# Moving the idle-answer products of a two-expert feed-forward from TensorE to GpSimd, in a one-core attention and FFN kernel

## The chip, the cores and the metric

The program runs on one NeuronCore of a Trainium2 chip. The metric is the device time of one execution in microseconds (us). TensorE is called PE here, VectorE DVE, ScalarE ACT, GpSimd POOL and SyncE SP; SP issues nearly all transfers. A lower time is better.

## The reference, cut to what matters

Sixteen batches of 112 tokens with 256 features go through cross attention (16 heads, 375 context rows), a feed-forward network with one shared and two routed experts, a masked attention over the same context, and an int8 product. Only the middle layer matters here:

```python
x = x + xattn(layernorm(x), ctx)                      # 16 heads
# the feed-forward of layer 0, 1024 hidden, experts 1 and 2:
top1   = argmax(softmax(xf @ gate_w.T))
masked = xf[None] * one_hot(top1).T[:, :, None]       # a token is zero for the other expert
h      = relu(einsum('end,edh->enh', masked, w1) + b1[:, None, :])
out    = (einsum('enh,ehd->end', h, w2) + b2[:, None, :]).sum(axis=0)
x = x + out + relu(xf @ sw1 + sb1) @ sw2 + sb2
x = x + masked_attention(layernorm(x), ctx)
x = x + int8_product(layernorm(x))
```

A token that is not sent to expert e still gets that expert's answer to a zero row, `relu(b1[e]) @ w2[e] + b2[e]`. The kernel calls this the idle answer of e; it is the same for all tokens and is added as a bias.

## The kernel before

The 16 batches run through the first attention in a loop, one batch after another; PE makes projections, scores and mixed values, and DVE, ACT and POOL share the rest. During the loop, `finish_attention`, `find_place` and `scatter` give each token a row in the DRAM tensor `routed`, so that rows of one expert stand together.

The feed-forward runs in nine segments s = 0 to 8: two of the shared expert, five slots of routed rows (s = 2 to 6, `FIRST_SLOT` = 2), two of the shared expert. Each works on 448 columns, in eight steps m = 0 to 7, one block of 128 hidden units each. Below, (s,m) names a step. In a step PE does `up(s,m)` (6 matmuls of 448 columns, split in high and low parts), then what the conditions in the loop add, then `down` of two steps earlier (6 matmuls). ACT makes the relu, DVE the low part `hid_lo`, which `down` waits for.

Around these steps stand moves whose step is fixed by hand:

- `turn_rows(s+1)` turns the rows of the next slot, loaded by SP's `load_rows` into `rows_in`, on PE into PSUM; ACT (`rows_out`) and DVE (`rows_rest`) make `xs_hi` and `xs_lo` of it, and `xs_ready` releases `up(s+1,0)`. It stands at step 6 of s = 1 and at step 3 of the slots. `split_shared` makes the same two operands for a shared segment.
- `turn_y(s-1)` turns the answer of the last segment back, into `MISC_BANK` (bank 7) and a bank of that segment. Its step is given by `turn_y_stage`. It waits until `xs_ready` of the next slot, because `MISC_BANK` is shared. ACT copies a slot's answer to `y_rows` one step later, and SP's `store_rows` writes it to DRAM.
- The experts' weights arrive in pieces of 1 MB in two buffers, `stage[0]` and `stage[1]`. `SPLIT_AT` says in which steps ACT (`piece_hi`) and DVE (`piece_lo`, one step later) split the halves of a piece. Piece 0 and 1 of `EXPERT_PIECE` are up and down weights of expert 1, piece 2 and 3 those of expert 2. `weights_split` counts finished pieces; a piece may be loaded when the one before the last is split.
- In (2,3) `idle_answers` makes the idle answers on PE, 32 matmuls on the split weights; DVE copies them to `idle_row`, 8 small matmuls in (2,5) turn them, and DVE's `expert_biases` follows in (2,6).
- At (0,5) PE turns the last two batches' tokens and counts the chosen ones; DVE makes them in step 4 of `finish_attention`.
- In s = 8 DVE's `norm3_merge(0)` adds the routed answers, which POOL gathers from DRAM after all `store_rows`. It stands in (8,2). SP loads context for the last attention (`load_ring`) between `store_rows(3)` and `store_rows(4)`, and the last two early buffers after `norm3_merge(1)`.

The main line of an engine's queue is strict: an instruction that waits holds everything behind it. SP's queue around the change is `load_piece(EXPERT_PIECE+2)`, `load_rows(0)` (waits for the scatters), `load_piece(EXPERT_PIECE+3)`, `load_rows(1)`.

## Time and profile before

| what | us |
|---|---|
| runs of the kernel | 961.36, 962.01, 964.01 (median 962.01) |
| the profiled execution, its own time | 964.01 |
| its span in the trace | 962.2 |
| first attention, until the last score product | 0 to 664 |
| feed-forward on PE | 665 to 873 |
| second attention, int8 product, output | 873 to 962 |
| PE busy | 905.1 |
| granted clock, mean | 0.982 |

The trace shows instructions with start and length, the chain of waits that ended last, and for each idle time what ended it. A clock of 1.00 is TensorE's upper level (2.4 GHz), 0.50 the lower (1.2 GHz). The rows themselves stand in their own section.

### The profile page before, as it was taken

Reading aid. Unit: us, or ns where it says so; the run is one execution under the profiler, and the core shown is the slowest. Engines: PE = TensorE matmul, PEld = TensorE weight load, DVE = VectorE, ACT = ScalarE, POOL = GpSimd, SP = SyncE. Lnnn points to the kernel's source line nnn. Section 1 sums busy time; section 2 is a strip of 40 time slices with the busy share of each in tenths; the row PEclk is TensorE's granted clock in tenths of the full one; section 3 lists DMA queues with packets and bytes.
Section 4 is the critical chain, followed back from the end, with each engine's and each line's share of the span. In section 5 each row is a group of like instructions: output and inputs, shape, how many; then the busy total and the mean of one; then the engine's idle time right before and its main releaser. Section 6 shows DMA issues by size and latency. Waiting matters only on the chain.

```text
span 962.2 us, 19821 instructions
## 1 busy us (share of the span) xinstructions
PE 905.1 (94%) x6730; PEld 796.0 (83%) x6730; DVE 623.5 (65%) x1634; ACT 525.8 (55%) x1258; POOL 269.6 (28%) x337
## 2 busy tenths in 40 slices
PE   5889999999999999999999999998989999989964
PEld 4778888898888988889888898887878999976643
DVE  6766666767657676576765767665644666337777
ACT  4656565555655556556565565644742554546633
POOL 1223333333433334233342333423100000042214
PEclk9999999999999999999999999999999999999995
DMA  9230000000000000000000000001540332435502
GB/s 288 100 101 17 2 18 5 21 16 5 21 0 21 16 5 21 0 21 16 5 21 0 21 16 5 5 1 59 152 147 20 117 116 84 138 104 165 155 3 77
DMA packets 29460, 50.57 MB, mean 53 GB/s; under 512 B 2480, under 2 KB 24080, under 8 KB 27648
## 3 DMA queue, kind: packets, MB, share of 16 engines
q1 hardware_dynamic: 27888, 46.42, 15.6%
q0 software_dynamic: 1536, 3.67, 1.3%
q8 instruction: 22, 0.36, 0.2%
q14 instruction: 14, 0.11, 0.0%
HBM read 41.83 MB, written 8.26 MB: 52 GB/s over the span
## 4 chain that ended last, share of the span: by engine, by line
PE 86%; DVE 6%; SPq 2%; ACT 2%; issue 2%; DMA 2%; POOL 0%; DVEq 0%; ACTq 0%; POOLq 0%
PE bank L1648 27%; PE bank L1677 9%; PE bank L1696 9%; PE bank L1662 8%; PE bank L1841 8%; PE bank L1861 7%; PE bank L1630 6%; PE bank L1717 5%; PE bank L1950 2%; PE bank L1968 1%; SPq L578 1%; DMA answers<-y_rows 1%; PE bank L1609 1%; DVE norm_stats L1022 1%; PE bank L1811 1%
## 5 line engine op out<-in xcount | busy, mean ns | idle before, releaser
L663 POOL TENSOR_TENSOR probs<-probs,row_rcp 112x375 f32<-112x375 f32 x256 | 202.4, 813 | 417.1 <-DVE row_rcp L1117 416.5
L783 ACT ACTIVATE probs<-bank,neg_max 112x375 f32<-112x375 f32 x256 | 144.4, 570 | 69.0 <-DVE neg_max L1111 68.9
L1677 PE MATMUL bank<-ident,probs 112*125 112x112 f32 x768 | 129.2, 278 | 2.6 <-DVE probs_t L1122 2.6
L1677 PEld LDWEIGHTS bank<-ident,probs 112*125 112x125 f32 x768 | 113.8, 188 | 18.8 <-issue 4.0
L1111 DVE TENSOR_REDUCE neg_max<-bank 112x1 f32<-112x375 f32 x256 | 123.3, 540 | 7.6 <-PE bank L1662 7.5
L1122 DVE COPY probs_t<-bank 125x336 f32<-125x336 f32 x128 | 64.7, 506 | 70.6 <-PE bank L1677 67.7
L755 ACT ACTIVATE k_parts<-bank 128x376 fp32r<-128x376 f32 x128 | 62.1, 485 | 70.2 <-PE bank L1648 70.0
L1648 PE MATMUL bank<-ctx_hi,wk_hi 128*128 128x376 f32 x256 | 97.4, 381 | 2.0 <-DVE k_parts L1102 1.8
L1696 PE MATMUL bank<-probs_t,v 125*64 125x112 f32 x1536 | 88.9, 266 | 0.6 <-ACT probs_t L771 0.6
L1696 PEld LDWEIGHTS bank<-probs_t,v 125*64 125x64 f32 x1536 | 75.0, 138 | 17.0 <-issue 16.9
L758 ACT ACTIVATE v<-bank 125x512 f32<-125x512 f32 x96 | 57.4, 598 | 57.2 <-PE bank L1648 57.2
L1102 DVE TENSOR_TENSOR k_parts<-bank,k_parts 128x376 fp32r<-128x376 f32 x128 | 69.9, 547 | 28.2 <-ACT k_parts L755 27.9
L1648 PE MATMUL bank<-ctx_lo,wk_hi 128*128 128x376 f32 x256 | 85.9, 336 | 0.0
L1648 PE MATMUL bank<-ctx_hi,wk_lo 128*128 128x376 f32 x256 | 85.4, 334 | 0.0
L1648 PE MATMUL bank<-wv_hi,ctx_hi 128*125 128x512 f32 x192 | 83.5, 435 | 0.0
L1662 PE MATMUL bank<-k_parts,q_parts 64*112 64x376 f32 x768 | 82.7, 347 | 0.0
L1648 PE MATMUL bank<-wv_hi,ctx_lo 128*125 128x512 f32 x192 | 75.8, 395 | 0.0
L1648 PE MATMUL bank<-wv_lo,ctx_hi 128*125 128x512 f32 x192 | 75.6, 394 | 0.0
L1662 PEld LDWEIGHTS bank<-k_parts,q_parts 64*112 64x112 f32 x768 | 61.5, 172 | 12.7 <-issue 7.9
L1411 DVE TENSOR_TENSOR hid_lo<-hid,hid_hi 128x448 fp32r<-128x448 f32 x72 | 44.9, 624 | 36.4 <-ACT hid_hi L914 34.8
L1630 PE MATMUL bank<-xn_t,wq_sb 128*128 (+1 forms) x512 | 64.4, 280 | 3.1 <-DVE x_all L1134 2.6
L912 ACT ACTIVATE hid<-bank,b_col 128x448 f32<-128x448 f32 x48 | 30.5, 635 | 66.2 <-PE bank L1841 59.2
(208 smaller groups left out, 1912.9 us busy)
## 6 DMA issues: line engine op xcount, KB each, us to landing
stage<-in_ffn_up SPq DMA_DIRECT2D x6, 1024.0 KB, 5.1
stage<-in_ffn_down SPq DMA_DIRECT2D x6, 1024.0 KB, 6.9
ctx_raw<-in_ctx_t SPq DMA_DIRECT2D x16, 375.0 KB, 3.4
ring_late<-in_ctx_t SPq DMA_DIRECT2D x10, 375.0 KB, 10.7
ring_late<-in_ctx_n SPq DMA_DIRECT2D x10, 375.0 KB
routed<-xn SPq DMA_DIRECT2D x1, 2240.0 KB, 9.5
rows_in<-routed SPq DMA_DIRECT2D x5, 448.0 KB, 5.8
answers<-y_rows SPq DMA_DIRECT2D x10, 224.0 KB, 3.0
```

The source lines that it names most:

```text
L663: eng.tensor_tensor(probs[s][:, :], probs[s][:, :], row_rcp[:, s:s + 1].broadcast_to([S, C]), ALU.mult).then_inc(probs_ready, 1)
L783: eng.activation(probs[r][:, :], SCORE_BANKS[i][0:S, 0:C], ACT.Exp, bias=neg_max[:, r:r + 1], accum_out=row_sum[:, r:r + 1]).then_inc(exp_ ...
L1102: eng.tensor_tensor(k_parts[cf][:, 1, k - K_UNIT, :], bank[k % 2][:, 0:CP], k_parts[cf][:, 0, k - K_UNIT, :].bitcast(F32), ALU.subtract) \
L1111: eng.tensor_reduce(neg_max[:, r:r + 1], SCORE_BANKS[k][0:S, 0:C], AX.X, ALU.max, negate=True) \
L1122: eng.tensor_copy(probs_t[i][:, :, :], turn_bank(i, project)[0:CJ, 0:JT * S] .rearrange("p (j s) -> p j s", j=JT)).then_inc(probs_t_ready[ ...
L1630: m = eng.matmul(bank[0][:, p * S:(p + 1) * S], wq_sb[:, kt, col:col + P], xn_t[:, kt, bf, :], start=(kt == 0), stop=(kt == KT - 1))
L1648: m = eng.matmul(dest, wp, ap, start=(n == 0), stop=(n == 3 * KT - 1))
L1662: m = eng.matmul(SCORE_BANKS[2 * p + e][0:S, 0:CP], q_parts[c][heads[e], a, 2 * v + p, :], k_parts[c][heads[e], b, 2 * v + p, :], start=(i ...
L1677: t = eng.transpose(turn_bank(i, project)[0:CJ, j * S:(j + 1) * S], probs[QUAD * v + i][:, j * CJ:(j + 1) * CJ], ident[0:S, 0:S])
L1696: m = eng.matmul(HEADS_BANK[DH * e:DH * e + DH, (s // 2) * S:(s // 2 + 1) * S], v_sb[c][:, j, s * DH:(s + 1) * DH], probs_t[2 * p + e][:, ...
L1841: mm = eng.matmul(bank[n % 3][:, 0:GT], wp, ap, start=(i == 0), stop=(i == 3 * KT - 1))
L1861: mm = eng.matmul(down_banks(s)[k][:, 0:GT], wp, ap, start=(m == 0 and i == 0), stop=(m == MT - 1 and i == 2))
```

## The change

The idle answers are no longer made on PE. POOL's new `idle_sum(e)` multiplies the down weights of expert e in place, in their `stage` buffer, by relu(b1[e]), once they are split, and adds the eight blocks up in three halving additions; the sum over partitions is left to four one-column matmuls in (2,7). A buffer may be loaded again only after its sum, so SP waits for `idle_summed` before two loads. `load_piece(EXPERT_PIECE+3)` moves ahead of `load_rows(0)`.

With it move: the splits of the experts' pieces (later), the turning and counting of the last tokens (step 5 to 4) and their places (DVE step 6 to 5), `split_shared(1)` (from before the segments into (0,7)), `turn_y` (step 6 to 5 in s = 2 to 6, step 3 to 5 in s = 7), `expert_biases` ((2,6) to (2,7)), `norm3_merge(0)` ((8,2) to (8,0)) with its statistics, and the wait for `b2_ready` (from `down(3,0)` to `turn_rows(4)`). SP no longer waits for `y_merged` before the last early context loads.

```diff
-        for n, i in ((5, 0), (7, 1), (10, 2), (13, 3)):
+        for s0, m0, i in ((0, 6, 0), (1, 0, 1), (1, 3, 2), (2, 1, 3)):
...
-            if s + 1 == FIRST_SLOT or s == NS - 1:
-                return 4
-            return 3 if s == NS - 2 else 6
+            return 4 if s + 1 == FIRST_SLOT or s == NS - 1 else 5
...
+                if i == EXPERT_PIECE + 3:
+                    eng.wait_ge(idle_summed, 1)
                 eng.dma_start(place, src).then_inc(half_loaded[i] if i < FFN_PIECE else stage_loaded[i % 2], 16)
...
             load_piece(EXPERT_PIECE + 2)
+            load_piece(EXPERT_PIECE + 3)
...
                 eng.wait_ge(weights_split, p)
+                if i == 0:
+                    eng.wait_ge(idle_summed, 2)
...
             load_rows(0)
-            load_piece(EXPERT_PIECE + 3)
             load_rows(1)
...
-            eng.wait_ge(y_merged, 2)
             for t in range(2 + len(ring_late), B):
                 load_ring(t)
...
+            def idle_sum(e):
+
+                if e == 0:
+                    eng.wait_ge(small_loaded, 16 * SMALL_LOADS)
+                    eng.tensor_scalar(idle_hid[:, :, :], b1_col[:, 1:3, :], 0.0, None, ALU.max).then_inc(idle_step, 1)
+                i = EXPERT_PIECE + 2 * e + 1
+                eng.wait_ge(weights_split, i + 1)
+                w = PIECES[i][3]
+                eng.wait_ge(idle_step, 3 * e + 1)
+                eng.tensor_tensor(w, w, idle_hid[:, e, :].rearrange("p (m a) -> p m a", a=1).broadcast_to([P, MT, D]),
+                                  ALU.mult).then_inc(idle_step, 1)
+                eng.wait_ge(idle_step, 3 * e + 2)
+                eng.tensor_tensor(w[:, 0:4, :], w[:, 0:4, :], w[:, 4:8, :], ALU.add).then_inc(idle_step, 1)
+                eng.wait_ge(idle_step, 3 * e + 3)
+                eng.tensor_tensor(w[:, 0:2, :], w[:, 0:2, :], w[:, 2:4, :], ALU.add).then_inc(idle_step, 1)
+                eng.wait_ge(idle_step, 3 * e + 4)
+                eng.tensor_tensor(idle_part[e][:, :], w[:, 0, :], w[:, 1, :], ALU.add).then_inc(idle_summed, 1)
...
-            split_shared(1)
...
+                if n == 7:
+                    split_shared(1)
...
-                        if m == 5:
+                        if m == 4:
                             for j in range(2):
                                 turn_tokens(1, B - 2 + j, bank[6][:, KT * S * j:KT * S * (j + 1)], xn[1 - j])
...
-                    if s == FIRST_SLOT and m == 3:
-                        idle_answers()
-                    if s == FIRST_SLOT and m == 5:
-                        eng.wait_ge(idle_step, 4)
-                        for a in range(2 * KT):
-                            o = eng.matmul(IDLE_BANK[:, a:a + 1], idle_row[:, a * P:(a + 1) * P], ones[0:2, 0:1],
-                                           start=True, stop=True)
+                    if s == FIRST_SLOT and m == 7:
+                        y_rows_free(s - 1)
+                        eng.wait_ge(idle_summed, 2)
+                        for e in range(2):
+                            for k in range(KT):
+                                o = eng.matmul(MISC_BANK[:, e * KT + k:e * KT + k + 1], idle_part[e][:, k * P:(k + 1) * P],
+                                               ones[:, 0:1], start=True, stop=True)
...
+                        if m == 0:
+                            norm3_merge(0)
+                        if m == 1:
+                            norm3_stats(0)
                         if m == 2:
-                            norm3_merge(0)
-                            norm3_stats(0)
+                            norm3_moments(0)
+                            norm3_ops(0, 0, 3)
```

SP's queue, from the up weights of expert 2 to the first read of `which`. Before:

```order
L495 DMA stage<-in_ffn_up 128x2048 [waits weights_split]
L551 DMA rows_in<-routed 112x4x256 [waits scattered]
L495 DMA stage<-in_ffn_down 128x2048 [waits weights_split]
L551 DMA rows_in<-routed 112x4x256
L588 TENSOR_LOAD which [waits which_ready]
```

After:

```order
L493 DMA stage<-in_ffn_up 128x2048 [waits weights_split]
L493 DMA stage<-in_ffn_down 128x2048 [waits idle_summed,weights_split]
L550 DMA rows_in<-routed 112x4x256 [waits scattered]
L550 DMA rows_in<-routed 112x4x256
L588 TENSOR_LOAD which [waits which_ready]
```

Both loads of rows now stand behind the load of the down weights, which waits for POOL's first sum.

PE, around the last tokens in s = 0; `bank1` is `up(0,4)`, `bank2` is `up(0,5)`, `bank3<-hid_hi2` begins `down(0,2)`, `bank3<-hid_hi0` begins `down(0,3)`. Before:

```order
L1841 MATMUL bank1<-xs_hi0,up_lo0 128x448
L1861 MATMUL bank3<-hid_hi2,down_hi0 128x448 [waits hid_ready]
...
L1841 MATMUL bank2<-xs_hi0,up_lo0 128x448
L1609 MATMUL bank6<-ident,xn1 128x112 [waits xn_ready1]
L1609 MATMUL bank6<-ident,xn0 128x112 [waits xn_ready1]
L1907 MATMUL bank7<-chosen,upto 112x1 [waits sum_ready,chosen_ready,x_added]
L1861 MATMUL bank3<-hid_hi0,down_hi0 128x448 [waits hid_ready]
```

After:

```order
L1859 MATMUL bank1<-xs_hi0,up_lo0 128x448
L1625 MATMUL bank6<-ident,xn1 128x112 [waits xn_ready1]
L1625 MATMUL bank6<-ident,xn0 128x112 [waits xn_ready1]
L1910 MATMUL bank7<-chosen,upto 112x1 [waits sum_ready,chosen_ready,x_added]
L1877 MATMUL bank3<-hid_hi2,down_hi0 128x448 [waits hid_ready]
...
L1859 MATMUL bank2<-xs_hi0,up_lo0 128x448
```

The two waits now stand ahead of `down(0,2)` and `up(0,5)`, right behind `up(0,4)`.

DVE, from the place of the last tokens to the first split half of the experts' weights. Before:

```order
L1314 TENSOR_TENSOR place<-offset,rank 112x2 [waits rank_ready]
L1009 TENSOR_TENSOR up_lo1<-stage0,up_hi1 128x1024 [waits weights_hi]
L1411 TENSOR_TENSOR hid_lo1<-hid1,hid_hi1 128x448 [waits relu_ready]
L1009 TENSOR_TENSOR up_lo1<-stage0,up_hi1 128x1024 [waits weights_hi]
L1411 TENSOR_TENSOR hid_lo2<-hid0,hid_hi2 128x448 [waits relu_ready]
```

After:

```order
L1328 TENSOR_TENSOR place<-offset,rank 112x2 [waits rank_ready]
L1427 TENSOR_TENSOR hid_lo0<-hid0,hid_hi0 128x448 [waits relu_ready]
L1427 TENSOR_TENSOR hid_lo1<-hid1,hid_hi1 128x448 [waits relu_ready]
L1162 CAST xs_hi1<-xn_t 128x896
L1164 TENSOR_TENSOR xs_lo1<-xn_t,xs_hi1 128x896 [waits xs_step]
L1030 TENSOR_TENSOR up_lo1<-stage0,up_hi1 128x1024 [waits weights_hi]
```

The operands of `up(1,0)` are now made behind `hid_lo` of (0,7), and each split half comes one step later.

## Rows read from the trace of the kernel before

**Rows 1.** The page: busy time by engine, and the chain that ended last
```profile
PE 905.1 (94%) x6730; PEld 796.0 (83%) x6730; DVE 623.5 (65%) x1634; ACT 525.8 (55%) x1258; POOL 269.6 (28%) x337
...
PE 86%; DVE 6%; SPq 2%; ACT 2%; issue 2%; DMA 2%; POOL 0%; DVEq 0%; ACTq 0%; POOLq 0%
```

**Rows 2.** Chain of waits, 640 to 840: start, length, engine and line
```profile
674.87 1.22 PE bank L1841 x6
...
703.92 0.96 PE bank L1823 x8
...
711.44 1.80 PE bank L1841 x6
713.24 2.24 PE bank L1861 x6
715.48 1.43 PE bank L1841 x6
...
721.77 3.74 PE bank L1889 x32
...
731.16 0.98 PE bank L1924 x8
...
752.25 1.22 PE bank L1841 x6
...
755.90 0.87 PE bank L1811 x8
```

**Rows 3.** Timeline of DVE, 664 to 722: start, length, line, out<-in, [idle before]
```profile
677.32 0.63 DVE L1411 TENSOR_TENSOR hid_lo<-hid,hid_hi 128x448 fp32r<-128x448 f32 x1 [0.76 <-ACT hid_hi L914]
677.86 0.73 DVE L1083 TENSOR_SCALAR xn<-x_all,norm_moments,norm_bits 112x256 f32<-112x256 f32 x2
...
679.50 0.17 DVE L1300 TENSOR_SCALAR chosen<-gate_sum 112x2 bf16<-112x2 f32 x1
...
693.83 0.62 DVE L1411 TENSOR_TENSOR hid_lo<-hid,hid_hi 128x448 fp32r<-128x448 f32 x1 [0.67 <-ACT hid_hi L914]
```

**Rows 4.** Timeline of DVE, 820 to 878
```profile
838.47 0.63 DVE L1411 TENSOR_TENSOR hid_lo<-hid,hid_hi 128x448 fp32r<-128x448 f32 x1 [1.81 <-ACT hid_hi L914]
...
839.67 1.09 DVE L1143 TENSOR_TENSOR xs_lo<-xn_t,xs_hi 128x896 fp32r<-128x896 f32 x1
...
858.80 1.23 DVE L1379 TENSOR_TENSOR x_all<-x_all,rows_in 112x1024 f32<-112x1024 f32 x1 [7.54 <-DMA rows_in<-answers,place]
```

**Rows 5.** Groups of instructions of POOL: form, count, busy us, mean ns
```profile
L663 POOL TENSOR_TENSOR probs<-probs,row_rcp 112x375 f32<-112x375 f32 x256 | 202.4, 813 | 417.1 <-DVE row_rcp L1117 416.5
...
L650 POOL TENSOR_TENSOR x_all<-x_all,bo_row 112x256 f32 x13 | 9.7, 743 | 0.0
...
L725 POOL TENSOR_TENSOR ring_late<-ring_late,x_biased 112x512 f32<-112x512 f32 x2 | 2.5, 1264 | 1.3 <-DVE ring_late L1577 1.3
```

**Rows 6.** DMA issues, 710.7 to 715: the rows issued behind a piece, us to landing
```profile
rows_in<-routed SPq DMA_DIRECT2D x1, 448.0 KB, 5.8
```

**Rows 7.** Waits, 664 to 722: who waited for whom, us, times, longest
```profile
PE bank L1841 <- DVE xs_lo L1357: 2.9, 1, 2.9
```

**Rows 8.** Timeline of DVE, 622 to 627, one small operation
```profile
622.59 2.67 DVE L1042 TENSOR_TENSOR norm_term<-norm_bits 112x1 f32<-112x1 f32 x1
```

**Rows 9.** Timeline of POOL, 620 to 630, the same place
```profile
622.88 2.35 POOL L663 TENSOR_TENSOR probs<-probs,row_rcp 112x375 f32<-112x375 f32 x3
```

**Rows 10.** Timeline of DVE, 744 to 768: operands of the next slot
```profile
753.85 1.15 DVE L1357 TENSOR_TENSOR xs_lo<-bank,xs_hi 128x448 fp32r<-128x448 f32 x2
```

**Rows 11.** Timeline of PE, 820 to 940: the stall in the last segment
```profile
862.04 0.47 PE L1861 MATMUL bank<-hid_hi,down_hi 128*128 128x448 f32 x1 [4.47 <-DVE hid_lo L1411]
```

**Rows 12.** Chain of waits, 815 to 962: first product of the second attention
```profile
873.21 1.27 PE bank L1950 x4
```

**Rows 13.** Gathers issued 852 to 857.2, no other transfer under way
```profile
DMA to landing us min/median/max: 2.6/2.6/2.7
```

**Rows 14.** Gathers issued 869 to 875, beside context loads
```profile
DMA to landing us min/median/max: 4.4/5.5/5.8
```

More of the change, by code:

```diff
@@ L385, in down_banks @@
             return (bank[3], bank[4]) if s % 2 == 0 else (bank[5], bank[6])
-        MISC_BANK, IDLE_BANK = bank[7], bank[6]
+        MISC_BANK = bank[7]
         def energy_bank(t):
@@ L925, in _ @@
                         piece_hi(i, h)
-                    if s == 0 and m == 6:
+                    if s == 0 and m == 5:
                         for j in range(2):
@@ L1878, in turn_group @@
                     t.then_inc(xn_turned[2], 1)
-            def idle_answers():
-                eng.wait_ge(idle_step, 3)
-                eng.wait_ge(weights_split, EXPERT_PIECE + 4)
-                eng.wait_ge(y_ready, KT * FIRST_SLOT)
-                for e, w in ((0, FIRST_W), (1, SECOND_W)):
-                    for m in range(MT):
-                        for i, t in enumerate((down_hi[w], down_lo[w])):
-                            o = eng.matmul(IDLE_BANK[0:2, e * D:(e + 1) * D], idle_pair[:, e, m, :], t[:, m, :],
-                                           start=(m == 0 and i == 0), stop=(m == MT - 1 and i == 1))
-                o.then_inc(idle_ready, 1)
             for s in range(NS):
```

39 lines of the change are left out of this document (14 added, 25 removed).

## Prediction, written before the changed kernel was run

> **What bounds the kernel now.** I read the page first: PE is busy for 905 of 962 us and holds 86% of the chain that ended last [rows 1]. Then I read the chain through the feed-forward, since every edit lies there: PE line after PE line, 1.22 us for each group of six matmuls [rows 2]. So a matmul removed there is worth its length, and a wait that PE meets there costs its length. PE waits noticeably at two places only. One is `up(2,0)`, which waits 2.9 us for the operands of slot 0 [rows 7]. The other is `down(8,3)`, 4.47 us, because DVE stands in `norm3_merge(0)`, which itself waits 7.54 us for the gathered answers [rows 4, 11]. After such a gap the clock is low for a while: the groups after the first gap took 1.80, 2.24 and 1.43 us in place of 1.22, a loss of 1.8 us [rows 2]. The reader should see that POOL is idle in this stretch but that SP, whose queue POOL now holds up, is not free.
>
> **The gain.** The 32 products take 3.74 us and the 8 that turn them 0.98 us [rows 2], on the path. The four new one-column matmuls cost about half of those 0.98 us; with the change of operands around them I put 0.6 us. Net: -4.1 us.
>
> **Segment 0.** PE now waits for the tokens right behind `up(0,4)`, at 674.87 + 1.22 = 676.09 [rows 2]. DVE makes them at 677.86 and the choice by 679.67 [rows 3], since it does so behind `hid_lo` of (0,4), which follows `up(0,4)`. The counts therefore run at 679.8 as before, but `down(0,2)` and `up(0,5)`, 2.43 us, are still to do: +2.4. The places come no earlier, so the scatters gain nothing. Next, `up(1,0)` needs `split_shared(1)`, now behind `hid_lo` of (0,7). Such a split ends at 839.67 + 1.09 = 840.76, 2.29 after its `hid_lo` began at 838.47 [rows 4]; that `hid_lo` begins 1.23 after its `up` ends (677.32 against 676.09). So operands are ready 3.5 us after `up(0,7)`, and PE has 1.22 us of `down(0,5)` to cover it: +2.3. Together +4.7: `up(1,0)` moves from 686.5 to 691.2.
>
> **The rows of slot 0.** `load_rows(0)` now stands behind a load that waits for POOL's first sum. That sum starts when DVE has split the down weights of expert 1, in (1,2): `hid_lo` there began at 693.83 [rows 3], now 698.5, and the split half ends 1.8 later, at 700.3. POOL's prices are not in the trace for 2048 elements. Its additions of 256 and 512 elements took 0.74 and 1.26 us, so about 2.04 ns an element and 0.22 us more; one with a broadcast operand took 0.81 for 375, or 1.58 ns [rows 5]. The product is then between 3.5 and 4.4 us, I take 3.9; the additions of 1024, 512 and 256 are 2.3, 1.3 and 0.7. The sum is 8.2 us, plus 1.2 for DVE operations that get in between (below): 709.7. The down weights go out, the rows behind them; rows issued 0.4 us behind such a piece landed 5.8 us after their issue [rows 6], with other rows behind 6.5 in all: 716.2. PE began this turn at 703.9 after a short wait for another tile [rows 2]; it came there at 703.2 and would now come at 707.9. So it stalls about 8 us, and turns 12.3 late.
>
> From there to `up(2,0)` at 711.44 it was 7.5 us. DVE split a weight half of 1.2 us ahead of the operands; it has moved away, and ACT's copy is then what they wait for (-0.8), and the low clock, paid before after `up(2,0)`, is paid ahead of it (+1.8, taken off behind it). Net at this place: +11.5.
>
> **Segment 2.** POOL's second sum starts when expert 2's down weights are split, 11.4 us after `up(2,0)` began (`up(2,3)` ends at 8.5, then 2.9). It is done 8.2 to 10 us later, at about 20, when PE reaches (2,7), so the new wait there is near nothing (-1 to +1). The price is elsewhere. A tiny DVE operation on two SBUF operands, 0.16 us long elsewhere, lasted 2.67 us and ended with POOL's three products at 625.2 [rows 8, 9]: DVE waited for POOL to end. There are eleven such places, one for each round of the loop. `hid_lo` too has two SBUF operands, and here it would meet 3.9 us and then 2.3 us. `hid_lo` of (2,4) is due 13.4 us after `up(2,0)`; it would end at about 16.4 to 18.7, the operands of slot 1 1.1 us later, and `turn_y` in (2,5), which waits for them since `MISC_BANK` is shared, stands ready at 14.1. A stall of 3.4 to 5.7 us, I take 5.0; without this blocking 0.4. A gap of that size is followed by the low clock: +1.8. Together +6.8.
>
> The Trainium skill, "SBUF — State Buffer", section "Who interferes with whom", states that a DVE instruction with two SBUF inputs and a GpSimd instruction that reads SBUF exclude each other for a whole instruction, whichever came first. By this rule the blocking holds for `hid_lo` as for the tiny operation, and DVE delays POOL in turn. The 2.67 us agree. [...]
>
> **Segments 3 to 5.** In (3,4) DVE splits a weight half and then makes the operands of the next slot, which end at 753.85 + 1.15 = 755.0 [rows 10]. `turn_y` stood at 755.90 and is now ahead of `down(3,3)` and `up(3,6)`, at 753.5 (`up(3,5)` ran from 752.25 [rows 2]). It waits 1.57 us, in each of three slots: +4.7. A gap of this size gives no low clock in my sum.
>
> Up to the end of the slots: -4.1 + 11.5 + 6.8 + 4.7 = +18.9 (the 4.7 us of segment 0 are within the 11.5).
>
> **The last segment.** Before, gathers landed at 858.80, `norm3_merge(0)` and its statistics followed, PE resumed at 862.04 and the first product of the second attention began at 873.21 [rows 4, 11, 12]: 14.4 us after the landing. Now DVE waits in (8,0), and PE stops at `down(8,1)`. From the landing to PE's resumption it is 1.9 us (the statistics come later), but two steps and `turn_y` more are left, 5.7 us: 18.8 us, so +4.4. The landing itself comes relatively earlier: answers of slot 3 are copied one step earlier, and SP's context loads and the last store, a chain set by the transfers, begin 2.4 us earlier. On the other side two pairs of context loads no longer wait for the merge and lie beside the gathers: a gather then takes 5.5 us to land and not 2.6 [rows 13, 14]: +2.5 (0 to 3). Sum: +4.5. The stall grows to about 9 us; its low clock was there before. The second attention starts that much later and is otherwise unchanged: no PE wait there is on a context load.
>
> **Sum.** 18.9 + 4.5 = +23.4 us. Against the profiled execution (964.01, its span 962.2 and 1.8 around it) 987.4; that run was 2.0 above the median of 962.01. For the median I forecast 985.
>
> **Rivals.**
> (1) POOL and DVE do not block each other on large operations. For it: `hid_lo` has never met POOL in this trace. Then the first sum is 1.2 us shorter and segment 2 costs 0.4: 985.4 - 7.6 = 978. Chance 0.20.
> (2) More low clock. PE would be idle for 2.2 us behind `up(0,4)` and for 0.8 more before the counts, and for 2.3 at (1,0); a gap of 2.9 us was followed by it. Each costs 1.8 and moves all later: 987 to 990. DVE starved through two POOL operations belongs here, +2. Chance 0.20.
> (3) The delays hide one another more than I add: PE, arriving late, finds the second sum, gathers and operands ready, and the landing is not slowed. Without 2.5 for the gathers and with the product at 3.5 us, and half of segment 2: 970 to 976. Chance 0.11.
> (4) Not slower. The mechanism is SP's queue: if POOL's first sum ended within 1.2 us of 700.3, rows would land before 707.9 and the stall would vanish, with it the delay of slot 0; if further the gathers landed as fast relative to POOL and SP, by the time DVE reaches the merge, the old 4.47 us and their low clock, 6.3 us, would go too. Then -4.1 - 0.8 - 6.3 + 4.7 + 4.7 + 0.4 = -1.4: 961. Against it: the shortest price from the rows is 7.7 us, six times the point from which it decides. Chance 0.03.
> The sum as I made it, 981 to 987: 0.46.
>
> **How the numbers follow.** Forecast 985. The range takes in rival 1 and most of 2, and the lower half of 3 is left out with the rest: 974 to 991. Less than 0.3% (2.9 us) can hardly be told from no change here. Faster by more 0.02, within it 0.02, slower 0.96.
>
> **What would show it.** In the changed profile: an idle of PE near 676 and one of 2.3 us ahead of `up(1,0)`; POOL with four operations of falling length from about 700; PE idle some 8 us ahead of the row turn with `rows_in` landing about 716; `hid_lo` of (2,4) far over 0.63 us; three waits of 1.6 us of `turn_y` on `xs_lo`; and a wait near 9 us in the last segment for the gathered rows. Wrong it would be if the rows landed before 708, if `hid_lo` kept its 0.63 us beside POOL, or if PE's last stall shrank.

## The result, and the profile after

| | before | changed |
|---|---|---|
| median of the runs beside each other, us | 963.01 | 992.78 |
| runs, us | 961.36 to 967.44 | 989.83 to 995.98 |
| ratio, 95% interval | | 1.0299 (1.027 to 1.0327) |
| the profiled execution, its span | 964.01, 962.2 | 991.05, 989.3 |
| first product of the feed-forward, start | 665.74 | 664.01 |
| F, feed-forward on PE (below) | 207.5 | 236.4 |
| from there to the end of the span | 89.0 | 88.9 |

The change costs 3.0%, some 29 us; the forecast was 985, its range ended at 991. **F** is the measure of everything that follows: from the start of the first `up` matmul to the end of the last `down` matmul in the timeline of PE. It grew by 28.9 us, and what stands behind it took as long as before. The part ahead of it is left out of F: in the 19 profiles of this study the feed-forward begins anywhere from 663.4 to 670.7, with nearly the same instructions ahead of it, and this spread of some 7 us is more than most edits below are worth.

The page of the changed kernel, busy time and the chain that ended last, beside [rows 1]:

```profile
PE 909.7 (92%) x6698; PEld 797.9 (81%) x6698; DVE 633.6 (64%) x1630; ACT 525.2 (53%) x1258; POOL 283.3 (29%) x346
...
PE 84%; DVE 8%; ACT 3%; DMA 2%; issue 2%; POOL 1%; SPq 0%; DVEq 0%; POOLq 0%; ACTq 0%
```

PE has 32 instructions fewer and is busy 4.6 us longer; the largest single part of that is more work at the lower clock level, 3.6 us of it in the feed-forward (the last column of the table below). The shares hide what happened: DVE's part of the chain rose by only 2 points. So one goes to the chain of waits, here from `up(0,4)` on (start, length, what):

```profile
673.12 1.23 PE bank L1859 x6
...
676.11 0.42 DVE xn L1104
...
676.58 1.00 PE bank L1625 x4
...
678.63 2.45 PE bank L1877 x6
681.08 2.24 PE bank L1859 x6
683.32 1.34 PE bank L1877 x6
...
689.73 0.62 DVE hid_lo L1427
690.35 0.55 DVE xs_hi L1162
...
690.93 1.10 DVE xs_lo L1164
...
692.07 1.50 PE bank L1859 x6
...
702.17 3.61 POOL stage L694
...
710.86 6.14 DMA rows_in<-routed
...
717.04 1.31 PE bank L1841 x8
```

The wait for the tokens is there, and three groups behind it took 2.45, 2.24 and 1.34 us in place of 1.22: the lower clock level, a loss of 2.4 us. The wait at `up(1,0)` follows, then POOL's sum, the load of the rows behind it, and the turn of the rows. What DVE did beside the first sum (timeline: start, length, line, operation):

```profile
702.32 3.48 DVE L1339 TENSOR_SCALAR which<-second 128x3 int32<-128x3 f32 x1
705.71 0.15 DVE L1340 TENSOR_SCALAR first<-second 128x3 f32<-128x3 f32 x1
705.90 3.72 DVE L1343 TENSOR_SCALAR b_part<-b_col,first 128x8 f32<-128x8 f32 x3
```

and beside the second, where `hid_hi` usually takes 0.39 us and `hid_lo` 0.63:

```profile
738.07 2.91 DVE L1425 CAST hid_hi<-hid 128x448 fp32r<-128x448 f32 x1 [1.02 <-ACT hid L933]
741.01 2.64 DVE L1427 TENSOR_TENSOR hid_lo<-hid,hid_hi 128x448 fp32r<-128x448 f32 x1
```

POOL's four operations of the second sum. The first two end at 740.7 and 743.2, and DVE's two operations end 0.3 and 0.5 us behind them, which is less than what each takes alone (0.39 and 0.63):

```profile
737.12 3.60 POOL L694 TENSOR_TENSOR stage<-stage,idle_hid 128x2048 f32<-128x2048 f32 x1 [26.73 <-DVE down_lo L1030]
740.81 2.37 POOL L697 TENSOR_TENSOR stage<-stage 128x1024 f32<-128x1024 f32 x1
743.25 1.53 POOL L699 TENSOR_TENSOR stage<-stage 128x512 f32<-128x512 f32 x1
744.86 0.76 POOL L701 TENSOR_TENSOR idle_part<-stage 128x256 f32<-128x256 f32 x1
```

The view of waits, PE's rows alone (us in total, times, longest), 664 to 722:

```profile
PE bank L1841 <- DMA rows_in<-routed: 3.2, 1, 3.2
...
PE bank L1827 <- DVE which L1339: 2.4, 1, 2.4
PE bank L1859 <- DVE xs_lo L1164: 2.4, 1, 2.4
PE bank L1625 <- DVE xn L1104: 2.2, 1, 2.2
...
PE bank L1877 <- DVE hid_lo L1427: 1.8, 1, 1.8
```

The same view, 722 to 870, with the four waits of `turn_y` (5.0 and three of 1.6) and the one in (2,7):

```profile
PE bank L1827 <- DVE xs_lo L1373: 9.7, 4, 5.0
...
PE bank L1927 <- DVE x_all L1382: 0.6, 1, 0.6
```

And 865 to 910, the last segment, where [rows 11] had 4.47 us:

```profile
PE bank L1877 <- DVE hid_lo L1427: 8.2, 1, 8.2
```

Set from the start of the feed-forward, against the same place before: `up(1,0)` is 7.5 us late, the turn of the rows 14.8, `up(7,0)`, the first product behind the slots, 23.8, the last `down` 28.9.

### The profile page after: what moved, and what is told of

Read it like the earlier page. It is cut to its first block, busy times and chain, and to the rows that moved or that the text cites. A ratio compares the mean times of both kernels' runs of the same rounds, so it can differ in the third digit from the quotient of the medians.

```text
span 989.3 us, 19767 instructions
## 1 busy us (share of the span) xinstructions
PE 909.7 (92%) x6698; PEld 797.9 (81%) x6698; DVE 633.6 (64%) x1630; ACT 525.2 (53%) x1258; POOL 283.3 (29%) x346
## 4 chain that ended last, share of the span: by engine, by line
PE 84%; DVE 8%; ACT 3%; DMA 2%; issue 2%; POOL 1%; SPq 0%; DVEq 0%; POOLq 0%; ACTq 0%
PE bank L1664 26%; PE bank L1693 9%; PE bank L1712 8%; PE bank L1678 8%; PE bank L1859 7%; PE bank L1877 7%; PE bank L1646 6%; PE bank L1733 5%; PE bank L1953 2%; PE bank L1971 1%; PE bank L1827 1%; PE bank L1625 1%; DVE hid_lo L1427 1%; DMA answers<-y_rows 1%; DMA rows_in<-routed 1%
## 5 line engine op out<-in xcount | busy, mean ns | idle before, releaser
L933 ACT ACTIVATE hid<-bank,b_col 128x448 f32<-128x448 f32 x48 | 30.5, 635 | 94.3 <-PE bank L1859 79.0
L1427 DVE TENSOR_TENSOR hid_lo<-hid,hid_hi 128x448 fp32r<-128x448 f32 x72 | 47.3, 657 | 46.7 <-ACT hid_hi L935 45.3
```

## The experiments

All but `store_early`, `half_in_wait` and `few_products` are edits of the changed kernel. The clock column is the **loss** by the lower level: over all `up` and `down` matmuls that take more than 0.24 us from start to start, what they take above the usual 0.2035. PE's waits are the sum of its idle times inside F. F, the waits and the clock loss come from one profiled execution of each kernel, the ratio from several executions.

| run | ratio to before (95%) | F | PE's waits | clock loss |
|---|---|---|---|---|
| before | 1 | 207.5 | 8.8 | 5.0 |
| changed | 1.0299 (1.027 to 1.0327) | 236.4 | 33.0 | 8.6 |
| changed_again | 1.0323 (1.0293 to 1.0353) | 237.5 | 31.0 | 11.2 |
| no_second_sum | 1.0234 (1.0187 to 1.028) | 232.7 | 27.7 | 10.2 |
| writes_only | 1.0234 (1.02 to 1.0268) | 229.8 | 29.1 | 8.2 |
| no_sums | 1.0173 (1.0128 to 1.0217) | 222.8 | 23.7 | 6.6 |
| rows_first | 1.028 (1.0224 to 1.0335) | 236.0 | 30.5 | 10.3 |
| tokens_back | 1.0298 (1.0266 to 1.033) | 230.9 | 30.7 | 6.4 |
| split_back | 1.0271 (1.0215 to 1.0326) | 236.3 | 30.5 | 10.7 |
| turn_y_back | 1.029 (1.0255 to 1.0325) | 233.3 | 27.9 | 11.2 |
| merge_back | 1.0285 (1.0253 to 1.0317) | 234.0 | 27.6 | 11.9 |
| context_late | 1.0269 (1.0229 to 1.0309) | 233.1 | 30.1 | 9.5 |
| moves_back | 1.0081 (1.0051 to 1.0112) | 213.3 | 16.2 | 6.1 |
| moves_back_no_sums | 0.9932 (0.9905 to 0.9959) | 204.0 | 8.9 | 4.4 |
| small_steps | 0.9999 (0.9968 to 1.003) | 210.2 | 13.7 | 5.9 |
| small_store | 0.9983 (0.996 to 1.0005) | 206.0 | 11.2 | 3.6 |
| few_products | 0.9949 (0.9927 to 0.997) | 203.6 | 8.3 | 4.9 |
| store_early | 0.9952 (0.9929 to 0.9975) | 201.4 | 4.3 | 3.3 |
| half_in_wait | 0.9905 (0.9874 to 0.9936) | 197.9 | 2.5 | 1.8 |

The 28.9 us of the changed kernel are 24.2 of waits and 3.6 of clock loss in the `up` and `down` matmuls. The idle-answer products take 3.8 less; the other small products of PE take 2.5 more, as some of them too ran at the lower level; the remaining 2.4 lie in the `up` and `down` matmuls, at the edges of the waits and in stretches where a group takes 1.24 us in place of 1.22.

Where the clock falls differs from execution to execution, so a single edit is judged by the stretch of F in which it stands, against both profiles of the changed kernel (`changed`, then `changed_again`), and only the large ones by the ratio. By the ratio alone none of the six edits that undo one move (`rows_first` to `context_late`) can be told from `changed`: their intervals overlap its own.

### Do POOL's sums hold DVE?

`no_second_sum` writes zeros in place of the second sum (and `no_sums` in place of both):

```diff
+                if e == 1:
+                    eng.memset(idle_part[e][:, :], 0.0).then_inc(idle_summed, 1)
+                    return
```

> The changed kernel, with POOL's second sum replaced by writing zeros to its result, so the idle answer of expert 2 is left out. Theory A (POOL's two longest operations hold DVE's operations for their whole length, and PE pays by the 5.0 us wait of turn_y in (2,5) and 1.8 us of low clock behind it): hid_hi and hid_lo near (2,4) go back from 2.91 and 2.64 us to about 0.4 and 0.63, turn_y does not wait, and the time falls by 6 to 7 us, to about 986. Rival B (the hold costs nothing that DVE would not have waited for anyway, because operands of slot 1 are late for another reason, such as the splits that were put one step later): turn_y still waits 3 us or more and the time falls by under 1.5 us.

Theory A. From `up(2,0)` to the last `down` it took 168.8 us and not 175.0 or 173.6: -6.2 or -4.8. PE's wait for `turn_y` is 0.5 us, and DVE has its usual lengths at the same place, in its timeline:

```profile
741.94 0.39 DVE L1428 CAST hid_hi<-hid 128x448 fp32r<-128x448 f32 x1 [1.03 <-ACT hid L936]
742.37 0.62 DVE L1430 TENSOR_TENSOR hid_lo<-hid,hid_hi 128x448 fp32r<-128x448 f32 x1
```

> The changed kernel with both POOL sums replaced by writing zeros, so both idle answers are left out. Theory A: beyond the run without the second sum, the rows of slot 0 are issued about 8 us earlier, PE's 3.2 us wait for them, its 2.4 us wait for the choice of experts (DVE which) and its 1.8 us wait for hid_lo go, and most of the low clock behind them: 7 to 10 us more, in all 13 to 17 us below the changed kernel, about 977. Rival C (the rows are late because the load of the down weights of expert 2 stands ahead of them on SP's queue, whatever POOL does): they land at most 3 us earlier, and the time falls by under 3 us beyond the run without the second sum.

Theory A again: F fell by 13.6 us in all. Some of it is chance: this profile has no low clock behind the tokens, ahead of POOL's first sum, so `up(1,0)` came 2.4 us earlier than in `changed`. Counted from there it is 11.2 us. Rival C is excluded: against the last run F is 10 us shorter, 7.7 of them behind `up(1,0)`, and the rows landed 44.1 us after the start of the feed-forward and not 54.7, with the load still ahead of them. One thing was not in either theory: PE does not turn the rows at once but waits 1.9 us, until DVE has added up the shared answer (`x_all`), because `turn_rows` writes to `MISC_BANK`, where that answer stands.

`writes_only` keeps POOL as busy there, but with operations that read nothing:

```diff
+                if e == 1:
+                    for k in range(4):
+                        eng.wait_ge(idle_step, 4 + k)
+                        eng.memset(w, 0.0).then_inc(idle_step, 1)
...
```

> The changed kernel, with POOL's second sum replaced by four operations that only write (zeros over the 2048 elements of the buffer), then zeros to its result, so expert 2's idle answer is left out. Theory A (what holds DVE is POOL reading the on-chip memory): DVE's hid_hi and hid_lo beside them keep 0.39 and 0.63 us, turn_y in (2,5) waits under 1 us, the time is that of the run without the second sum, about 987. Rival (any POOL operation on the on-chip memory holds DVE for its length): hid_hi or hid_lo there last as long as one write, well over 1 us, and turn_y waits over 2 us.

The timeline of POOL in this run:

```profile
738.25 7.69 POOL L696 MEMSET stage<- 128x2048 f32 x4 [27.60 <-DVE down_lo L1037]
```

and that of DVE:

```profile
739.22 1.08 DVE L1432 CAST hid_hi<-hid 128x448 fp32r<-128x448 f32 x1 [1.03 <-ACT hid L940]
740.34 0.62 DVE L1434 TENSOR_TENSOR hid_lo<-hid,hid_hi 128x448 fp32r<-128x448 f32 x1
740.88 1.15 DVE L1380 TENSOR_TENSOR xs_lo<-bank,xs_hi 128x448 fp32r<-128x448 f32 x2
```

`hid_lo`, with two operands from SBUF, kept 0.62 us beside a write, where it took 2.64 beside a read. `hid_hi`, a cast with one operand, took 1.08 once and ended about with the first of the four writes (738.25 + 1.92 = 740.17); that is 0.7 us more than usual, and PE's wait for `turn_y` came to 1.1 us, 0.1 above the limit set for theory A. So reads are what holds the two-operand form; for the cast, one row hints at the writes too. F from `up(2,0)` on was 168.6 us, as in `no_second_sum`.

The Trainium skill, "SBUF — State Buffer", section "Who interferes with whom", makes this very difference: two SBUF inputs on DVE collide with GpSimd's reads, not with its writes, while `cast` and `tensor_scalar` may run in modes that take the whole shared port pair. The traces agree: 2.64 and 0.62 us for `hid_lo`, 3.48 for `which`, 2.91 and 1.08 for the cast.

### Is it the order of the loads?

```diff
-            load_piece(EXPERT_PIECE + 3)
             def load_rows(k):
...
             load_rows(1)
+            load_piece(EXPERT_PIECE + 3)
```

> The changed kernel with both loads of routed rows ahead of the load of expert 2's down weights on SP's queue. Theory D (the rows are only one of three waits in that place; PE would stand at the choice of experts, 2.4 us, and at hid_lo, 1.8 us, anyway, since POOL holds DVE): only the 3.2 us wait and perhaps 1.8 us of low clock go: 3 to 5 us below the changed kernel, about 988.5. Rival E (as predicted, the rows are the whole delay of about 8 us in this place): 8 to 10 us, about 984. Rival F (expert 2's down weights, now behind the rows, make a new wait in slot 1): under 2 us.

F was 236.0, 0.4 below `changed` and 1.5 below `changed_again`, which had the same low clock ahead of this place. Rival F has the number, not the mechanism: there is no new wait in slot 1. The rows were there, but PE met the next late thing, by the view of waits, 664 to 728:

```profile
PE bank L1827 <- DVE which L1339: 2.5, 1, 2.5
...
PE bank L1841 <- issue: 1.8, 1, 1.8
```

The second row is the wait for `x_all`, which DVE, held by POOL until 717.2, finished at 722.4, and PE turned at 722.47. Of the 7.3 us that PE lost here in the changed kernel (2.4 + 1.8 + 3.2) the rows' own share is 0.4 to 1.5. Theory D names the right cause and gives it more than twice its size; E falls.

### What does each move cost?

```diff
-                        if m == 4:
+                        if m == 5:
                             for j in range(2):
                                 turn_tokens(1, B - 2 + j, bank[6][:, KT * S * j:KT * S * (j + 1)], xn[1 - j])
...
```

> The changed kernel with the turning and counting of the last tokens back at step 5 of segment 0 and their places at DVE's step 6. Theory A: PE's waits of 2.2 and 0.5 us behind up(0,4) go, and with them the low clock of the next three groups (2.4 us): 4 to 5 us below the changed kernel, about 988. Rival B (the wait in segment 0 is hidden later, since PE then only waits longer for the rows of slot 0, whose landing is set by POOL and SP): the POOL sum starts as late as before and the time falls by under 1.5 us. The low clock is lost in (0,2) to (0,4) only if a gap of 2.7 us is what lowers it; if it stays, the gap was not its cause.

`up(1,0)` came 4.8 us earlier (23.3 after the start of the feed-forward and not 28.1), 3.3 of it were left at `up(2,0)`, since this time the gap at `up(1,0)` was followed by 1.4 us of low clock, and F fell by 5.5. The ratio does not show it: 1.0298, as for `changed`. The profiled execution began its feed-forward 5.8 us later than that of `changed`, which hides the gain there; whether the other executions did the same is not shown. Theory A by this one trace, not by the ratio.

```diff
             probs_out(4 * B - 1, 1, False)
+            split_shared(1)
...
-                if n == 7:
-                    split_shared(1)
```

> The changed kernel with split_shared(1) back ahead of the segments. Theory A: PE's wait of 2.4 us at up(1,0) goes, all of it reaches the end since everything later hangs on PE: 2 to 3 us below the changed kernel, about 990. Rival B (DVE and POOL set slot 0 and the delay is hidden there): 0 to 0.7 us. Rival C (the operation of 2.3 us then stands at the end of the first attention and delays the segments by as much): 0.

The 2.4 us at `up(1,0)` were gone, `up(2,0)` came 0.9 us earlier than in `changed` and 3.4 earlier than in `changed_again`. At the end PE waited 8.7 us for the gathers in place of 8.2 and 7.9. F was 236.3, lower by 0 or by 1.1. It lies between A and B, and the ratio's interval holds both.

```diff
-            return 4 if s + 1 == FIRST_SLOT or s == NS - 1 else 5
+            if s + 1 == FIRST_SLOT or s == NS - 1:
+                return 4
+            return 6 if FIRST_SLOT < s < FIRST_SLOT + SLOTS - 1 else 5
```

> The changed kernel with turn_y of the segments 3 to 5 back at step 6. Theory A: three waits of 1.6 us go, and part of the 1 us by which groups between them took 1.24 in place of 1.22 us: 4.7 to 6 us below the changed kernel, about 987.5. Rival B (what PE waits for is only met one step later, or the gathers at the end, whose start hangs on the last answers' copies, take the gain back): under 2.5 us.

The three waits are gone. From the turn in segment 2 to the last `down` it took 149.7 us and not 155.6 or 154.2: -5.9 or -4.5. Theory A.

```diff
-                        if m == 0:
+                        if m == 2:
                             norm3_merge(0)
-                        if m == 1:
                             norm3_stats(0)
-                        if m == 2:
+                        if m == 3:
                             norm3_moments(0)
...
```

> The changed kernel with norm3_merge(0) back at (8,2). Theory A (DVE stands in the merge from (8,0) on, PE stops two steps earlier and has these steps left when the rows land): 4 to 6 us below the changed kernel, about 988. Rival B (the landing of the gathered answers sets the end wherever the merge stands, since the merge's chain behind it is the same length): under 1 us.

The same stretch took 150.8 us: -4.8 or -3.4, the first within theory A, the second a little under it and far above rival B. PE's last wait is 4.3 us, about that of [rows 11].

```diff
+            eng.wait_ge(y_merged, 2)
             for t in range(2 + len(ring_late), B):
                 load_ring(t)
```

> The changed kernel with SP again waiting for the merge before its last early context loads. Theory A (these loads lie beside the gathers and slow them): the gathers' landing falls from 5.1 us to about 2.6, the last stall of PE from 8.2 to 5.7 us, and the stretch from the first product of the feed-forward to its last falls by 2.5 us. Rival (the loads end before the gathers, or what slows them is the store of the last answers itself): landing still over 4.5 us and under 0.7 us of change.

The landing of the last gather that the merge needs, in the chain of `changed`:

```profile
875.19 5.08 DMA rows_in<-answers,place
```

and in the chain of `context_late`:

```profile
874.87 2.64 DMA rows_in<-answers,place
```

PE waited 5.9 us and not 8.2, and the stretch fell by 2.8 or 1.4. Theory A, since the landing and the wait fell as expected; against `changed_again` the gain is smaller than the 2.5 expected.

### Do the parts add up?

> The changed kernel with every move undone that it makes beside the sums: tokens and places, split_shared(1), turn_y in segments 3 to 5, norm3_merge(0), the order of the rows and expert 2's down weights, and SP's wait before the last context loads. What is left are POOL's two sums, the splits of weights one step later, and the 4.1 us that PE saves. Theory A (the costs add up as in the single runs: tokens 5.5, split 2, turn_y 5.3, merge 4.8, rows 1 to 2, context 2.5): about 20 us below the changed kernel in the feed-forward, 971 to 975, still slower than before since the sums cost over 11 us and PE gains 4. Rival (they cover one another, or uncover other waits): 978 or more.

(All six edits above together.) F fell by 23.0 us. The single edits, each against `changed`, sum to 5.5 + 0 + 5.9 + 4.8 + 2.8 + 0.4 = 19.4. Together they take off some 4 us more. The surplus lies between `up(1,0)` and `up(2,0)`: `moves_back` took 3.1 us less there than `changed`, while `tokens_back` and `split_back` took 1.5 and 1.7 more, each with some 1.5 us of low clock behind a gap that it had left. So the edits do not cover one another. The time, 970.4 us, is just under the range of theory A. What is left over before is 5.9 us. `turn_y` of segments 2, 6 and 7 stands where the changed kernel has it, so this rest is not that of the sums alone.

> The kernel moves_back with both POOL sums replaced by writing zeros, so both idle answers are left out. Theory A (what is left of the loss there are POOL's holds of DVE and the low clock behind them; the later splits of weights cost nothing): the waits of 2.5, 1.8 and 5.0 us go and the feed-forward, first up product to last down product, takes what it took before less the products, 207.5 - 4.1 = 203.4 us. Rival (the splits one step later cost by themselves): 205 us or more, with PE waits for weights or operands that the kernel before did not have.

204.0, nearer to 203.4 than to 205: theory A by the number. The waits are not those of the kernel before, though. PE waits 1.9 us for `x_all` at the turn of the rows (0.7 before), 0.4 in (2,5) and 0.6 in (2,7), 2.2 us that are new; against them stand 0.8 us less at `up(2,0)` and 1.3 less at the last stall. So what is left of the moves costs 0.6 us on balance, and what the later splits cost by themselves is not shown. The difference between these two kernels, 9.3 us, is what POOL's sums cost by themselves, with `turn_y` of segment 2 in step 5, against 3.5 to 3.8 us saved on PE. How much of it would go with that `turn_y` back in step 6 was not tried.

> The kernel before, with 2 of the 32 idle products on PE and the other 30 left out, so the idle answers are wrong in value. It measures the most that the change can win on PE. If PE sets the end here, 30/32 of 3.74 us go, 3.5 us: 959.5. If other work (the operands of slot 1, rows, the last gathers) would hold PE anyway: 0 to 1.5 us.

```diff
-                    for m in range(MT):
-                        for i, t in enumerate((down_hi[w], down_lo[w])):
-                            o = eng.matmul(IDLE_BANK[0:2, e * D:(e + 1) * D], idle_pair[:, e, m, :], t[:, m, :],
-                                           start=(m == 0 and i == 0), stop=(m == MT - 1 and i == 1))
+                    o = eng.matmul(IDLE_BANK[0:2, e * D:(e + 1) * D], idle_pair[:, e, 0, :], down_hi[w][:, 0, :],
+                                   start=True, stop=True)
```

F fell by 3.8 us: 3.3 of them are there by `up(7,0)`, where 3.5 were expected, and 0.5 come of a shorter last wait (3.97 us in place of 4.47). PE's products are worth about their length.

### Is it the length of one operation or of all?

`small_steps` is `moves_back` with the sums cut up:

```diff
-                eng.tensor_tensor(w, w, idle_hid[:, e, :].rearrange("p (m a) -> p m a", a=1).broadcast_to([P, MT, D]),
-                                  ALU.mult).then_inc(idle_step, 1)
...
+                for m in range(MT):
+                    eng.tensor_tensor(w[:, m, :], w[:, m, :], idle_hid[:, e, m:m + 1].broadcast_to([P, D]),
+                                      ALU.mult).then_inc(idle_step, 1)
...
```

> The kernel moves_back with each POOL sum in 15 operations of 256 elements (8 products, 7 additions) instead of 4 of 2048 to 256: the same arithmetic, in all about 10 us instead of 8.2. Theory A (DVE is held for the rest of one POOL operation at a time, and gets in between two): hid_hi and hid_lo beside a sum last at most 1.4 us each in place of 2.6 to 2.9, PE's 5.0 us wait for turn_y falls to 1 to 2.5 us and its 2.5 and 1.8 us in segment 1 to under 1.5 in all: 5 to 8 us below moves_back, about 964. Rival (DVE does not get in between POOL's operations, so only the total length counts): the wait of 5.0 us grows to 6 or 7 and the time rises by 2 us, to about 972.

Theory A in its mechanism, not in its time: DVE gets in between two of POOL's operations. The longest of DVE's operations on large tiles near the first sum was 1.76 us, near the second 1.04, and the wait for `turn_y` fell from 5.0 to 0.8 us. But the mixing has a price for both. POOL's timeline of the first sum:

```profile
698.18 4.62 POOL L699 TENSOR_TENSOR stage<-stage,idle_hid 128x256 f32<-128x256 f32 x8 [7.98 <-DVE down_lo L1038]
702.75 4.93 POOL L704 TENSOR_TENSOR stage<-stage 128x256 f32<-128x256 f32 x4
707.64 3.44 POOL L707 TENSOR_TENSOR stage<-stage 128x256 f32<-128x256 f32 x2
```

and DVE's beside it and behind it:

```profile
704.27 1.76 DVE L1038 TENSOR_TENSOR up_lo<-stage,up_hi 128x1024 fp32r<-128x1024 f32 x1
705.96 1.14 DVE L1433 TENSOR_TENSOR hid_lo<-hid,hid_hi 128x448 fp32r<-128x448 f32 x1
707.02 1.74 DVE L1038 TENSOR_TENSOR up_lo<-stage,up_hi 128x1024 fp32r<-128x1024 f32 x1
708.69 1.27 DVE L1388 TENSOR_TENSOR x_all<-x_all,bank 112x512 f32<-112x512 f32 x2
```

An addition of 256 elements, 0.72 us alone, took 1.1 to 1.8; a split of 1024 on DVE 1.76 and not 1.22. The first sum lasted 13.7 us in place of the 10 expected, and PE waited 4.0 us for `x_all`. The second lasted 11.3, and PE waited 2.0 us in (2,7) for it. F is 210.2, 3.1 below `moves_back` where 5 to 8 were expected, and 2.8 above before; the ratio, 0.9999, shows no change against before.

### A version that beats both

The last wait of the kernel before, 4.47 us [rows 11], is for gathers that POOL may issue only after the last store of answers, and SP had that store behind two more context loads. `store_early`, on the kernel before:

```diff
-            for t in range(2, 2 + len(ring_late)):
+            for t in range(2, 5):
                 load_ring(t)
             eng.wait_ge(down_ready, FIRST_SLOT + SLOTS)
             store_rows(4)
+            for t in range(5, 2 + len(ring_late)):
+                load_ring(t)
```

> The kernel before, with the last store of answers ahead of the last two early context loads on SP's queue. Theory A (the gathers wait for a store that stands behind context loads, not for the answers themselves): the last store is issued earlier, PE's 4.47 us at down(8,3) and the 1.7 us of low clock behind it go: 4 to 6 us below the kernel before, about 957.5. Rival B (the answers themselves are late, the store was not waiting on the queue): under 1 us. Rival C (the two context loads, now later, lie beside the gathers and slow them by 2 to 3 us): 1 to 3 us.

SP's timeline in the kernel before, the last store:

```profile
840.93 4.12 SPq L570 DMA_DIRECT2D answers<-y_rows  x2
```

and with the edit:

```profile
834.44 0.82 SPq L570 DMA_DIRECT2D answers<-y_rows  x2
```

Each row is two issues; the second ended 179.3 us after the start of the feed-forward before, and 171.9 us after it with the edit. PE's last wait and the low clock behind it are gone, F fell by 6.1 us. Theory A.

`small_store` is the same edit on `small_steps`:

> small_steps with the last store of answers ahead of the last two early context loads, the edit that took 6.1 us from the feed-forward of the kernel before. If small_steps costs the feed-forward 1 us or less beyond the kernel before, and the store's 4.9 to 6 us come on top: 958 to 960. If POOL's holds in the middle are paid in full and the end no longer hides anything: 961 or more, and the sums do not pay beside the run store_early (958.6).

F is 206.0, 4.7 above `store_early`, and the median 962.90, in the range given for sums that do not pay.

`half_in_wait` is `store_early` with the 16 products of expert 1 moved from (2,3) into PE's wait ahead of `up(2,0)`, in `bank[4]`, which is free there:

```diff
...
+                    if s == FIRST_SLOT and m == 0:
+                        idle_answers(0)
                     up(s, m)
...
```

> The kernel before with the early store of the run store_early, and with expert 1's 16 idle products on PE ahead of up(2,0), where PE waits 2.9 us for the operands of slot 0, in place of (2,3). Theory A (that wait is free time for PE): the wait falls by 1.9 us, to about 1.0, the products of (2,3) by the same 1.9 us, and if the clock then does not fall behind the shorter gap another 1.65 us goes: 2 to 3.6 us below store_early in the feed-forward, 198 to 199.5 us; time about 955.5. Rival (PE's other work, or DVE's copy of the first half, holds up(2,0) or down(2,0)): under 1 us.

PE's wait there, 2.9 us before [rows 7], in the view of waits:

```profile
PE bank L1844 <- DVE xs_lo L1359: 1.0, 1, 1.0
```

and no low clock follows it. F is 197.9, 3.5 below `store_early` and 9.6 below before; the ratio is 0.9905. Theory A, with both its terms: PE waits 1.9 us less, and 1.6 us of low clock are gone.

### Was the profiled execution typical?

> The changed kernel once more, nothing edited. Theory A (the low clock behind the gap at up(1,0) is a part of most of its runs, and was missing in the first profile by chance): this profile shows 1.6 us of loss behind up(1,0) and 0.9 behind the turn of the shared answer, and the feed-forward is 236.4 to 239 us; ratio to before 1.028 to 1.032. Rival (the first profile is typical, the other kernels differ there): no loss behind up(1,0), feed-forward 236.4 us again.

Theory A, with the ratio, 1.0323, at its upper end. The groups from `up(1,0)` on, which take 1.22 us at the upper level, in the chain of this profile:

```profile
695.26 1.48 PE bank L1859 x6
696.74 2.10 PE bank L1877 x6
698.84 1.92 PE bank L1859 x6
```

and in that of the first profile of the same kernel, behind the same gap of 2.4 us:

```profile
692.07 1.50 PE bank L1859 x6
693.57 1.24 PE bank L1877 x6
694.81 1.25 PE bank L1859 x6
```

## Why the prediction was right or wrong

The direction and most of the mechanisms held; the time was 7.8 us above the forecast and 1.8 above the range. In the first profile F grew by 28.9 us where 23.4 were forecast, and the steps below account for these 5.5 us. The rest of the 7.8 lies outside F, in how far single executions stand from the medians. By its steps:

- **The gain, -4.1**: nearly right. The new one-column products of (2,7) took 0.9 us, as long as the 8 small ones before (0.98), and not half, so it is -3.8. `few_products` took 3.8 us off, `moves_back_no_sums` 3.5.
- **Segment 0, +4.7**: mis-sized, the first step that failed. `up(1,0)` came 7.5 us late. The two waits were there as worked out (2.2 and 0.5 behind `up(0,4)`, 2.4 at `up(1,0)`), but the sum gave neither gap a low clock and left that to rival 2. It cost 2.4 us behind the tokens in both profiles of the changed kernel, and in `changed_again` another 1.6 behind `up(1,0)`, and 0.9 behind the wait for `which`. Three profiles with the same two waits had no low clock behind the tokens (`writes_only`, `no_sums`, `context_late`; in `writes_only` the three groups there took 1.33, 1.22 and 1.22 us), and in them `up(1,0)` came 5.0 us late, 0.3 from the forecast. So the waits were right, and the term that the sum put at nothing, the low clock behind them, measured 2.4 to 4.0 us. With 2.4 us less the median is 990.4, inside the range. `tokens_back` took 5.5 off F.
- **POOL's first sum**: 8.2 us forecast, 8.2 measured (702.17 to 710.4), without the 1.2 us for DVE getting in between: nothing of DVE got in between its steps. The product took 3.60 us, within the bounds of 3.5 and 4.4. The Trainium skill, "GPSIMD Engine Reference", section "Elementwise — side-by-side cycle accounting", has 4497 ns for a `tensor_tensor` addition of 2048 fp32 elements. The product here, whose second operand is broadcast, was 0.9 us shorter.
- **The rows of slot 0, +11.5 at `up(2,0)`**: measured 15.7, of which 1.6 is the low clock that moved from behind it to ahead of it, so 14.1; the excess of 2.6 is that of segment 0, carried on. The size of the stall was right, 7.3 us for "about 8", but the reason given was only a part of it, so the agreement is partly luck: DVE, held at `which` and at `b_part`, made 4.1 of it, and with the rows on time `rows_first` gained 0.4 to 1.5 us. The text had applied the hold to segment 2 and not here.
- **Segment 2, +6.8**: the wait is 5.0 to the digit, and behind it the low clock cost 1.0 us in the `up` and `down` groups and 0.8 in the turn, 1.8 as forecast; `no_second_sum` took 6.2 or 4.8 off. (The small operation of 2.67 us stands at twelve places in the trace of before, not eleven.) The wait in (2,7), called near nothing, is 0.6 us, for DVE's `x_all` and not for POOL, which had ended at 745.6.
- **Segments 3 to 5, +4.7**: three waits of 1.58 us; `turn_y_back` took 5.9 or 4.5 off. From `up(2,0)` to the end of the slots it was 23.8 - 14.1 = 9.7 where 6.8 + 4.7 - 4.1 = 7.4 were forecast; of the difference of 2.3, 0.6 is the wait in (2,7) and 0.3 the smaller gain, and the rest was not traced to single places.
- **The last segment, +4.5**: measured 28.9 - 23.8 = 5.1. The merge's place cost 4.8 or 3.4 (`merge_back`; worked out as 4.4) and the gathers beside context loads 2.8 or 1.4 (`context_late`; 2.5). The stall was 8.2 us for "about 9". Its low clock, taken as unchanged, cost 3.0 us with the turn behind it in the first profile and 1.8 in `changed_again`, where it had cost 1.7.
- **Rival 1** (no blocking) is out by `no_second_sum`, **rival 3** (delays hide one another) by `moves_back`, where together the edits took off more than one by one; only at the rows and, a little, at the last gathers did one delay cover another. **Rival 4** needed rows before 707.9; they landed at 717.0. **Rival 2**, with a chance of 0.20, has the mechanism that happened, but its 987 to 990 was short as well, by 2.8 us of the median. It should have been in the sum: the kernel before has two gaps over 2 us, 2.9 and 4.5, and both are followed by the lower level. The range ended at 991 since it took in one or two more such losses, not those of both gaps with the small waits.

What stays open: why the same gap is followed by the lower level in one execution and not in the next; why the gap of 2.1 us at `up(2,0)`, which the changed kernel and all its edits have, was followed by it in none of their 15 profiles; and whether the 1.24 us that groups take in some stretches (in place of 1.22, about 1 us over F) comes of what runs beside them. It came and went between profiles and was not tried.

## What to carry to other kernels

An idle engine is not free: price work moved to POOL by whom it holds, and look on DVE for every operation that would fall beside a long POOL operation, also tiny ones and casts. A gap that one opens on PE can cost more than its length when the kernel's own trace shows a low clock behind such gaps, so count that in the sum itself. And before taking work off a busy engine, look for its waits: the 16 products moved into an existing wait, and one store moved ahead in a queue, brought 1% where this change, the sums with all its moves, lost 3%.

## What the runs showed of the hardware that was not expected

- Beside POOL operations that read and write SBUF, DVE operations with one SBUF operand were held as well: a `TENSOR_SCALAR` of 3 elements for 3.48 us, a cast for 2.91. Beside one that only writes, `hid_lo` with two operands kept 0.62 us.
- In short steps the two engines slow each other down where both are busy: beside DVE's splits 0.72 us became 1.1 to 1.8 for POOL's addition of 256, and 1.22 became 1.76 for DVE's split of 1024.
- A gap of 2.4 us of PE at `up(1,0)` was followed by the lower clock level in nine of the ten profiles that have it (losses of 1.4 to 1.7 us), and one of 2.2 and 0.5 to 0.7 us behind `up(0,4)` in seven of ten. Of the nine profiles that lack the one gap or the other, none shows the loss at that place.
- A gather of answers landed 5.1 us after its issue beside context loads (`changed`) and 2.6 without (`context_late`).
